# Two-layer adapter and expert FFN kernel: chunk 0 of the weights in two transfers, chunk 2 issued by ScalarE, one cleared product fewer

### What does this kernel compute?

```python
# layer 0: adapter rank 32, one expert of 8
c0 = x @ W0.T + bias0 + 0.5 * (x @ A0[label0]) @ loraB0.T
x = x + sum_e onehot(top1(c0 @ route.T)) * score * (c0 @ A_e.T) @ Bw_e.T
# layer 1: adapter rank 16, two experts of 8, and a base product
c1 = x @ W1 + (x @ A1[label1]) @ B1[label1]
w = softmax(c1 @ W_router.T), top 2, renormalised
x = x + c1 @ W_base.T + b_base + 2.0 * sum_e w_e * (c1 @ A_e.T) @ B_e.T
```

### Which lines change?

ScalarE runs a small activation into a new tile `act_table`, waits for it, and then issues the transfer of chunk 2. SyncE sends chunk 0 as two transfers, columns 392 to 904 first (256 KB) and columns 0 to 392 second (196 KB) with a semaphore of its own, then the labels, chunk 1 and chunk 3. TensorE waits for the second transfer only ahead of the block of columns 0 to 392 of chunk 0; ScalarE's copy of chunk 0 waits for both. The cleared-tile products are seven instead of eight.

```diff
--- before.py
+++ after.py
@@ -68,6 +68,7 @@
 
 
         ident = sb("ident", [P, P])
+        act_table = sb("act_table", [P, 1])
         ident_r = sb("ident_r", [P, P], F32R)
         diag = sb("diag", [P, NCAT + KC - 1])
         expert_no = sb("expert_no", [P, E])
@@ -153,6 +154,7 @@
 
 
         ident_rounded = sem("ident_rounded")
+        table_loaded, side1_in = (sem(n) for n in ("table_loaded", "side1_in"))
         labels_in, exp_b_in, b_base_in, lora1_gathered, w1_rest_in = (
             sem(n) for n in ("labels_in", "exp_b_in", "b_base_in", "lora1_gathered", "w1_rest_in"))
         x_loaded = [sem(f"x_loaded_{i}") for i in range(2)]
@@ -198,7 +200,7 @@
 
         FIRST = 2
 
-        WARM = 8
+        WARM = 7
 
         Z_G0, Z_U0, Z_BIAS, Z_U1, Z_G1_STACK = 1, 2, 3, 4, 5
 
@@ -243,10 +245,11 @@
                              lora_a0[bass.ds(label, 1)].rearrange("a p c r -> p a c r")
                              ).then_inc(a0_gathered[b // 2], 16)
 
-            load_cat1_w1(0)
+            sp.dma_start(cat1_w1_n[:, 0, NB:NFIRST], cat1_w1[:, 0, NB:NFIRST]).then_inc(cat1_w1_in[0], 16)
+            sp.dma_start(cat1_w1_n[:, 0, 0:NB], cat1_w1[:, 0, 0:NB]).then_inc(side1_in, 16)
             sp.dma_start(labels_n[0:1, :, :], labels.rearrange("(a l) b -> a l b", a=1)).then_inc(labels_in, 16)
-            for k in range(1, KC):
-                load_cat1_w1(k)
+            load_cat1_w1(1)
+            load_cat1_w1(3)
             for k in range(KC):
                 sp.dma_start(w0_cat0_n[:, k, :], w0_cat0[:, k, :]).then_inc(w0_cat0_in[k], 16)
             sp.dma_start(cat1_w1_n[:, :, NFIRST:NW], cat1_w1[:, :, NFIRST:NW]).then_inc(w1_rest_in, 16)
@@ -455,7 +458,9 @@
                 split = []
                 for piece, n in enumerate((1, 0)):
                     a, b = BLOCKS[n]
-                    if (k, n) in EXACT:
+                    if (k, n) == (0, 0):
+                        pe.wait_ge(side1_in, 16)
+                    elif (k, n) in EXACT:
                         pe.wait_ge(cat1_w1_in[k], 16)
                     else:
                         split.append((piece, n))
@@ -799,6 +804,8 @@
 
             def high_first(k, a, b):
                 act.wait_ge(cat1_w1_in[k], 16)
+                if k == 0:
+                    act.wait_ge(side1_in, 16)
                 copy(cat1_w1_s[HIGH][:, k, a:b], cat1_w1_n[:, k, a:b]).then_inc(cat1_w1_high, 1)
 
             def pack_w0(k):
@@ -806,6 +813,9 @@
                 copy(w0_packed[:, k, 0:KC // 2, :],
                      w0_cat0_n[:, k, 0:D].rearrange("p (d c) -> p c d", c=KC)[:, 0:KC // 2, :]).then_inc(w0_low_packed, 1)
 
+            act.activation(act_table[:, :], nc.const_aps.tensor(0.0, [P, 1]), ACT.Copy).then_inc(table_loaded, 1)
+            act.wait_ge(table_loaded, 1)
+            act.dma_start(cat1_w1_n[:, 2, 0:NFIRST], cat1_w1[:, 2, 0:NFIRST]).then_inc(cat1_w1_in[2], 16)
             high_first(0, 0, NFIRST)
             for k in range(1, KC):
                 high_first(k, NCAT if k == 2 else NB, NFIRST)
```

### What did one profiled run look like?

The page is one execution under the profiler, slowest core; times in us unless marked ns, Lnnn a source line. Parts: engine busy times, 40 slices in busy tenths (PEclk is TensorE's granted clock), DMA queues, the critical chain, the costliest instruction groups (busy, mean ns, idle before and its releaser), DMA issues.

```text
span 87.6 us, 1719 instructions
## 1 busy us (share of the span) xinstructions
PE 84.0 (96%) x578; PEld 82.2 (94%) x578; DVE 53.2 (61%) x207; ACT 34.6 (40%) x98; POOL 24.5 (28%) x52
## 2 busy tenths in 40 slices
PE   6999999999999999999999999999999999999970
PEld 6978999999999999999999999999999999999950
DVE  0009899446556963248499368559549479618850
ACT  5076967755336731331343140407131316024230
POOL 7999032999650022504000200400110200000000
PEclk9999999999999999999999999999999999999999
DMA  2899999654242089900006503030003003000333
GB/s 23 325 355 365 393 405 378 199 141 167 85 143 72 6 289 245 163 13 0 0 0 137 223 7 120 4 120 0 0 0 127 0 4 120 0 0 0 120 120 120
DMA packets 7031, 10.92 MB, mean 125 GB/s; under 512 B 744, under 2 KB 4328, under 8 KB 7022
## 3 DMA queue, kind: packets, MB, share of 16 engines
q1 hardware_dynamic: 6878, 10.68, 37.6%
q10 hardware_dynamic: 144, 0.13, 0.4%
HBM read 7.70 MB, written 2.10 MB: 112 GB/s over the span
## 4 chain that ended last, share of the span: by engine, by line
PE 96%; DVE 0%; issue 0%
PE acc L407 48%; PE layer L501 10%; PE layer L407 7%; PE acc L466 6%; PE bank_x_u L616 4%; PE acc L476 4%; PE bank_x_u L407 3%; PE layer L440 3%; PE acc L568 2%; PE layer L395 1%; PE bank_gated L440 1%; PE bank_x_u L449 1%; PE bank_gated L395 1%; PE layer L601 1%; PE acc L574 1%; PE layer L512 1%
## 5 line engine op out<-in xcount | busy, mean ns | idle before, releaser
L407 PE MATMUL acc<-m_b,x_t 128*128 128x408 f32 x84 | 17.7, 354 | 0.0
L407 PEld LDWEIGHTS acc<-m_b,x_t 128*128 128x128 f32 x84 | 15.1, 188 | 0.0
L407 PE MATMUL acc<-m_a,x_t 128*128 128x256 f32 x84 | 12.1, 284 | 0.0
L407 PEld LDWEIGHTS acc<-m_a,x_t 128*128 128x128 f32 x84 | 11.1, 189 | 0.1
L893 DVE TENSOR_TENSOR cat_w_s<-cat_w_n,cat_w_s 128x512 fp32r<-128x512 f32 (+3 forms) x10 | 6.0, 634 | 7.0 <-ACT cat_w_s L740 7.0
L501 PE MATMUL layer<-m,x_t 128*128 128x168 f32 x64 | 10.3, 306 | 0.0
L341 POOL CAST m_b<-lora_g 128x64 fp32r<-128x64 f32 x8 | 1.9, 234 | 28.9 <-PE acc L407 28.9
L501 PEld LDWEIGHTS layer<-m,x_t 128*128 128x128 f32 x64 | 9.4, 190 | 0.1
L740 ACT ACTIVATE x_t<-x_f 128x512 fp32r<-128x512 f32 x8 | 5.1, 633 | 8.4 <-DVE x_f L983 8.2
L407 PE MATMUL acc<-cat_w_s 128*128 128x392 f32 (+1 forms) x48 | 8.2, 316 | 0.0
L407 PEld LDWEIGHTS acc<-cat_w_s 128*128 128x128 f32 x48 | 7.3, 188 | 0.0
(11 more groups left out here) (120 smaller groups left out, 165.2 us busy)
## 6 DMA issues: line engine op xcount, KB each, us to landing
x_t<-in_x_turned_dram SPq DMA_DIRECT2D x4, 512.0 KB, 3.7
cat_w_n<-in_cat_w_dram SPq DMA_DIRECT2D x4, 452.0 KB, 4.8
out_dram<-y SPq DMA_DIRECT2D x7, 256.0 KB, 2.0
w_cat_n<-in_w_cat_dram SPq DMA_DIRECT2D x4, 340.5 KB, 6.9
g_stack<-g SPq DMA_DIRECT2D x3, 196.0 KB, 4.6
cat_w_n<-in_cat_w_dram SPq DMA_DIRECT2D x1, 512.0 KB, 7.7
lora_a_g<-in_lora_a_dram SPq DMA_DIRECT2D x8, 64.0 KB, 2.0
exp_b_n<-in_exp_b_dram SPq DMA_DIRECT2D x1, 512.0 KB, 6.9
```

The costliest lines, as they stand in the source:

```text
L407: last = pe.matmul(dst, left[a], right[b], start=start and n == 0, stop=stop and n == 2, skip_group_check=True)
```

### How long did it take before?

| what | value |
|---|---|
| time, median of 3 runs | 89.64 us (89.18 to 89.91) |
| profiled execution's own time | 89.33 us |
| its span in the trace | 87.6 us |
| TensorE busy | 84.0 us, 96% of the span |
| VectorE, ScalarE, GpSimd busy | 53.2, 34.6, 24.5 us |
| mean granted TensorE clock | 0.998 |
| data moved in the first slices of 2.2 us | 23, 325, 355, 365, 393, 405 GB/s |

### Did it help?

Slower: a run takes 2.1% more time than it did.

| | median | runs |
|---|---|---|
| before | 89.41 us | 88.75 to 89.91, 4 runs |
| after | 91.27 us | 91.07 to 91.45, 4 runs |

The ratio is 1.0211, interval 1.0166 to 1.0257: about 1.9 us slower. The profiled execution after took 91.31 us, its span is 89.5 us beside 87.6.

A forecast was written before the change was run, and what follows sets the result against it. TensorE was taken to bound the kernel where the change acts. Without sharing the sum was 0.24 to 0.47 us faster, with it about 0.1 to 0.2 us slower; forecast 89.7 us, range 88.8 to 90.5.

The forecast's parts named there:

- TensorE bounds the head of the kernel: Where the change acts, the chain of waits was taken to be TensorE work from 0.78 us onward.
- The first piece of chunk 0 lands near 3.9 us: Head of kernel: 256 of 452 KB land 0.5 us before the old 4.39 us; real work can start near 4.07 us.
- The cleared products run at half rate and the rest at full: TensorE's first 16 instructions take 0.235 us each, later 136-column instructions 0.115 us.
- the removed cleared product brings 0.24 to 0.47 us: Head of TensorE's chain: two instructions removed, 0.47 us; only about 0.24 us gained if the rate steps up near 4.5 us.
- Chunk 1 is issued about 0.4 us later: SyncE's queue: chunk 1 goes out one SyncE issue later, about 0.4 us.
- Sharing bandwidth lands chunk 1 about 0.6 us later: Chunk 2 beside chunk 1: landing near 6.4 us, copy ending near 7.0, TensorE waiting about 0.5 us.
- The forecast of the way to slower: Queues share evenly: chunk 1 lands at 7.36 us, copy ends near 8.0, 1.2 us past 6.76, giving 90.8 us.
- Chunk 2's earlier landing buys nothing: Chunk 2, landing at 7.36 us before, would land earlier without gain, since TensorE reaches it at 9.05 us.

### Why was the prediction wrong?

The main cause: chunk 2, issued on ScalarE's queue at 2.28 us, right behind chunk 1's issue at 2.04, took turns with it on the same DMA engines (52% and 48% of them from 5.5 to 6 us). Chunk 1 landed at 8.11 us instead of 5.79, and TensorE, which before had waited for nothing there, waited 2.21 us for ScalarE's copy of it. The landing is the last of sixteen signals; the middle of them moved from 5.15 to 7.02 us. With chunk 2 alone put back on SyncE the kernel took 89.93 us instead of 91.27: 1.34 us of the 1.86 us lost, and the middle of chunk 1's signals lay at 5.63 us. With 196 of its 452 KB left on ScalarE's queue it took 90.63 us, with the middle at 6.37 us.

Point by point:

- TensorE bounds the head of the kernel, and a wait for chunk 1 would go into the end undiminished: right. The first products of chunk 1 start at 8.81 us instead of 6.81, TensorE's work from the products of layer 0's weights on starts 1.99 us later, and the span is 1.9 us longer.
- The first piece of chunk 0 lands near 3.9 us, and real work starts near 4.07: about right. The piece landed near 3.7 us (2.9 us after its issue at 0.74), and the cleared products ended at 4.10 us.
- The cleared products run at half rate and the rest at full: not quite. Before, the first two products of chunk 0 were at half rate as well; the trace's record of the granted clock begins, at full, at 5.29 us.
- Real work that starts earlier runs at half rate at first, so the removed cleared product brings 0.24 to 0.47 us: the sense was right, the size can't be read from one pair of traces. The row of chunk 0's products ended at 6.59 us (3.90 + 2.69) and before at 7.27 (4.41 + 2.86), 0.68 us sooner. But the clock rose at 4.59 us in the changed kernel instead of 5.29. That moment varies between executions (3.85 to 6.88 us in the traces here). By estimate, half of the 0.70 us, 0.35, was therefore luck, and half of the 0.44 us by which the products began sooner (4.54 to 4.10), 0.22, the change's; together that is 0.57 of the 0.68 us. None of it came through, since TensorE then waited. In the kernel with all transfers back on SyncE and chunk 1 as its third issue, where the clock rose only at 6.88 us, they even ended later than before, though they began sooner.
- Chunk 1 is issued about 0.4 us later: right, at 2.04 us instead of 1.56. With chunk 1 put ahead of the labels again, and chunk 2 left on ScalarE's queue, the kernel took 90.97 us, 0.3 us less, within the overlap of the intervals.
- Sharing bandwidth lands chunk 1 about 0.6 us later: this is the step that failed. The mechanism was right, its size was off: it was 2.32 us, so TensorE waited 2.21 us and not 0.5. The prediction gave no working for the 0.6 us. Chunk 2's 452 KB at 390 GB/s alone take 1.16 us, so 0.6 us could only hold if about half of chunk 1 were through before chunk 2's packets came. The trace shows no such head start: from 4.0 to 4.5 us the engines moved 94 GB/s instead of 398, and when the flow picked up both chunks had packets waiting. From there chunk 1 went at half bandwidth. Half of 390 GB/s makes 2.3 us of its 452 KB, and from 4.4 us that is 6.7 us. The middle of the signals, at 7.02 us, fits that nearly; the landing came another 1.1 us later, since it is the last of the sixteen, where before it was 0.6 us behind the middle. The sum had no term for this, and no run here shows its cause.
- The forecast of the way to slower, chunk 1 landing at chunk 2's old 7.36 us and 90.8 us in all, named this mechanism and still undershot: it, too, charged chunk 2's bytes but no late start. It was nearer to what came than the forecast of 89.7 us, whose range ended at 90.5 and left it out.
- Chunk 2's earlier landing buys nothing: right in what it says, but it didn't land earlier at all. It landed at 8.3 us (issued at 2.28, 6.0 us to landing), later than its old 7.36.

On the turns, the Trainium skill, "DMA: Bandwidth & Descriptors", section "Queues, rings and completion order", says that each DMA engine goes round between the queues that have work for it, a packet at a time. The trace agrees: 27 packets of one queue and 28 of the other in half a microsecond, each one row of the chunk, and the signals of both chunks came nearly together (the second of chunk 1 at 6.84 us, the first of chunk 2 at 7.06). With 196 KB in smaller packets on ScalarE's queue the counts were still 40 and 39. The Trainium skill, "DMA: Bandwidth & Descriptors", section "Issuing engines are not separate DMA queues", says that transfers started by several engines at once save only the time of issuing, since they run on the same 16 DMA engines. The trace agrees here as well: issuing chunk 2 took ScalarE 0.41 us, about what SyncE was spared, and both queues together moved 398 GB/s from 5.5 to 6 us, as one queue had before from 4.0 to 4.5 us.

What stays open: the kernel with chunk 2 back on SyncE is still 0.5% slower than before (interval 0.2 to 0.9%). The labels' place explains it in part at most: with chunk 1 issued ahead of the labels as well, it took 89.80 us beside 89.50, an interval that holds no difference. No run tells the cost of chunk 0 in two transfers from that of seven cleared products. And chunk 2 on ScalarE's queue with chunk 0 in one piece took 90.33 us, 0.84 us more than the kernel before, although chunk 1 landed at 5.62 us there; the cause was not seen in the one trace. So the turns with chunk 1 are shown as the cost in the changed kernel, and not as the only way in which moving chunk 2 can cost.

### What carries over to other kernels?

A second queue added no bandwidth here, where the DMA engines were full: the transfer put there was served in turns with the one that was needed first, and moved bytes ahead of it. Price such a move by what the urgent transfer loses, bytes beside it over full bandwidth plus its own later start (here 1.16 + 0.48 = 1.64 us by estimate), against the slack read from the trace (0.4 us). That is less than the 2.3 us of delay measured, but enough to show the wait. Where something must go on a second queue, look at what its issue comes behind, and let it come behind all that is needed sooner, but not behind what is needed later.

### What did the runs show of the hardware that was not expected?

- Transfers of both queues began in the order of their issues, not each as soon as its own queue was free. Issued at 2.28 us behind chunk 1 and ahead of chunk 3, chunk 2 had its first packets by 4 us; issued at 2.27 us behind chunks 1 and 3, between 5.5 and 6 us; issued at 4.06 us, behind part of the next weights as well, after 7.5 us.
- The moment at which TensorE's products go from half rate to full differs between executions. The views show a granted clock of 1.00 from the start, but the trace's record of it begins later: at 5.29 us before and 4.59 us after, at 3.85 us with chunk 2 back on SyncE, at 6.42 us where chunk 2 alone went to ScalarE, at 6.88 us with chunk 1 ahead of the labels and all on SyncE. The products' pace doubles at these times: in the changed kernel, products of 256 columns started 0.42 us apart ahead of it and 0.21 us apart behind it. TensorE had worked without a wait from 0.78 us in all of them. With the same TensorE instructions and the same start, twelve instructions from 4.54 us took 3.33 us in the kernel before, and 3.82 us from 4.53 us where chunk 2 alone went to ScalarE, with no wait between them in either.
- Where chunk 2 was issued behind the copy of chunk 0, the traced execution's granted clock fell to 0.5, the lower of its two levels, from 12.8 us on, after TensorE had waited 2.11 us for chunk 2 until 11.46 us.
- The turns of two queues went by packets and not by bytes: 40 packets and 0.13 MB of one, 39 and 0.06 MB of the other in the same half microsecond, where the other's packets were of 1568 bytes.
- One of a transfer's sixteen signals can come far behind the rest: with chunk 2 back on SyncE fifteen of chunk 1's came by 6.02 us and the last at 7.39.
- ScalarE's issue of a transfer, placed behind a copy in its program, went out at 4.06 us while the copy ran from 4.05 to 5.01 us.
